# A graph layer with experts: four edge chunks per loop turn, degrees one tile on, sums kept in PSUM, split ahead of the tile

## The edit

The diff does six things. (1) The edge loops take four chunks a turn, with bounds halved, a ring of 4 turns, and on VectorE one `tensor_tensor` comparison with broadcast operands in place of two (now four chunks' worth) `tensor_scalar`; `masked` becomes fp16. (2) The key-value products accumulate in two PSUM banks that are opened by a product with zeros; they are copied once at the end by two engines. (3) The degrees of a tile are computed after the features of the next one, with two buffers for `h_b`, `sum_hi`, `sum_lo` and `pdeg`; the bias is added apart, and the aggregation takes the last tile's low part late. (4) The bias is loaded ahead of the first adjacency tile. (5) Products with zeros that nobody reads are put on TensorE at the start (18 and 10) and at the end of routing (14). (6) The first expert's split of gate and up weights is halved, one half ahead of the first token tile.

```diff
+def keep_busy(pe, scr, bank, n):
+    for _ in range(n):
+        pe.matmul(bank[:, 0:HALF], scr["zero"][:, 0:P], scr["zero"][:, :].unsqueeze(1).to_broadcast([P, 4, P]), start=True, stop=True)
+QUADS = (NPAIR + 1) // 2
+HELD = 2 * QUADS
...
+            act.wait_ge(kv_mm, C)
+            nc.scalar.copy(kvT[:, half(0)], bank[6][:, :])
-            def add_kv(m):
-                for h in range(2):
-                    dve.wait_ge(kv_mm, m + 1)
-                    dve.wait_ge(kv_added, 2 * m + h + 1)
-                    nc.vector.tensor_tensor(kvT[:, half(h)], kvT[:, half(h)], bank[6 + h][:, :], ALU.add).then_inc(kv_added, 1)
+            dve.wait_ge(kv_mm, C)
+            nc.vector.tensor_copy(kvT[:, half(1)], bank[7][:, :])
+                link(nc.vector.tensor_scalar(bounds[:, :, :], bounds[:, :, :], 1, None, ALU.logical_shift_right))
...
-                pe.wait_ge(kv_added, 2 * m + 2)
+                if m == 0:
+                    for h in range(2):
+                        pe.matmul(bank[6 + h][:, :], zero[:, :], zero[:, :].unsqueeze(1).to_broadcast([P, 4, P]), start=True, stop=False)
                 for j in range(C):
-                    i = mm3(..., True, True)
+                    i = mm3(..., False, False)
             pe.wait_ge(scr["go"], 1)
+            keep_busy(pe, scr, bank[7], 18)
             turn_x(0)
+            keep_busy(pe, scr, bank[7], 10)
...
-        HOT = 8
+        HOT = 4
-        masked = sb("p2_masked", [EC, NCH], F32)
-        row = sb("p2_row", [EC, HOT, 2, FOLD], BF16)
+        masked = sb("p2_masked", [EC, 2 * HELD], F16)
+        row = sb("p2_row", [EC, HOT, 4, FOLD], BF16)
...
-                        for j in range(2):
-                            i = nc.vector.tensor_scalar(pick(row, at, j), nodes[:, :], masked2[:, bass.ds(p, 1), j], None, ALU.is_equal)
-                        i.then_inc(hot_ready, 1)
+                        both = [EC, 4, FOLD]
+                        nc.vector.tensor_tensor(row[:, bass.ds(at, 1), :, :].rearrange("p o j i -> p (o j) i"), nodes[:, :].unsqueeze(1).to_broadcast(both),
+                                                masked2[:, bass.ds(p, 1), :].rearrange("p o j -> p (o j)").unsqueeze(2).to_broadcast(both), ALU.is_equal).then_inc(hot_ready, 1)
-                        for j in range(2):
-                            m = pe.matmul(a[:, 0:FOLD], pick(col, p, j), pick(row, at, j), start=False, stop=False)
+                        for j in range(4):
+                            m = pe.matmul(a[:, 0:FOLD], pick(quad, p, j), pick(row, at, j), start=False, stop=False)
...
+            sp.dma_start(bias[:, :], io["gb"].to_broadcast([T, D])).then_inc(bias_in, 16)
             load_degree(0)
-            sp.dma_start(bias[:, :], io["gb"].to_broadcast([T, D])).then_inc(bias_in, 16)
...
+            degree_sum(0, 0)
+            dve.wait_ge(bias_in, 16)
+            with dve.Fori(0, NT // 2 - 1) as i:
                 for b in range(2):
-                    tile(2 * i + b, b)
+                    add_bias(2 * i + b, b)
+                    degree_sum(2 * i + b + 1, 1 - b)
+                    scale(2 * i + b, b)
...
-            degree(0)
             features(1, 1, first=True)
-            degree(1)
-            with pe.Fori(1, NT // 2) as i:
+            degree(0, 0)
+            with pe.Fori(1, NT // 2 - 1) as i:
                 for b in range(2):
                     features(2 * i + b, b)
-                    degree(2 * i + b)
+                    degree(2 * i + (b - 1), 1 - b)
...
                 for j in range(NT):
+                    if j == last:
+                        pe.wait_ge(lo_done, 2 * NT)
+                        pe.matmul(pagg[h][:, :], counts(at_hi[:, t % 2, :], j), hs_lo[:, j, col], start=False, stop=False)
                     m = pe.matmul(pagg[h][:, :], counts(at_hi[:, t % 2, :], j), hs_hi[:, j, col], start=False, stop=j == NT - 1)
...
             down(first + 3)
+            keep_busy(pe, scr, pgu1, 14)
...
+            split_gu(0, range(C // 2))
             x_high(0)
-            split_gu(0)
+            split_gu(0, range(C // 2, C))
```

More of the change, by code:

```diff
@@ L159, in project_kv @@
         sem = ctx.sem
-        col, pad = scr["col"], 4 * (NPAIR * T - 8 * D)
+        col, pad = scr["col"], 4 * (HELD * T - 8 * D)
         x_tail = sb("p1_x_tail", [P, 6 * D], F32)
-        assert nc.lookup_mloc(x_tail).addr == nc.lookup_mloc(col).addr + 4 * NPAIR * T
+        assert nc.lookup_mloc(x_tail).addr == nc.lookup_mloc(col).addr + 4 * HELD * T
         xT_hi, xT_lo = at("p1_xT_hi", [P, 2, C * T], F32R, col, pad), at("p1_xT_lo", [P, 2, C * T], F32R, col, pad + 8 * D)
@@ L199, in project_kv @@
         t_mm, t_hi_done, t_lo_done = sem("p1_t_mm"), sem("p1_t_hi_done"), sem("p1_t_lo_done")
-        kv_mm, kv_added = sem("p1_kv_mm"), sem("p1_kv_added")
+        kv_mm = sem("p1_kv_mm")
         edges_in, iotas, edge_step, inside_ready, counted = sem("p1_edges_in"), sem("p1_iotas"), sem("p1_edge_step"), sem("p1_inside_ready"), sem("p1_counted")
@@ L361, in t_low @@
                     nc.vector.tensor_tensor(t_lo[:, m % 2, half(h)], bank[2 * (m % 2) + h][:, :], t_hi[:, m % 2, half(h)].bitcast(F32), ALU.subtract).then_inc(t_lo_done, 1)
-            def add_kv(m):
-                for h in range(2):
-                    dve.wait_ge(kv_mm, m + 1)
-                    dve.wait_ge(kv_added, 2 * m + h + 1)
-                    nc.vector.tensor_tensor(kvT[:, half(h)], kvT[:, half(h)], bank[6 + h][:, :], ALU.add).then_inc(kv_added, 1)
-            for h in range(2):
-                nc.vector.memset(kvT[:, half(h)], 0.0).then_inc(kv_added, 1)
             norm_stats(0, 0)
@@ L450, in edge_bounds, with no_column @@
                 link(nc.vector.tensor_tensor(nearest[:, :], nearest[:, :], before[:, :], ALU.min))
+                link(nc.vector.tensor_scalar(last[:, :], last[:, :], 1.0, None, ALU.add))
                 link(nc.vector.tensor_copy(bounds[:, 0, :], nearest[:, :]))
                 link(nc.vector.tensor_copy(bounds[:, 1, :], last[:, :]))
+                link(nc.vector.tensor_scalar(bounds[:, :, :], bounds[:, :, :], 1, None, ALU.logical_shift_right))
+            def no_column(c):
+                nc.vector.memset(col[:, c, :, :], 0.0)
             def columns(a, z):
@@ L472, in _ @@
                     columns(a, z)
-            add_kv(C - 1)
+                if m == C - 2:
+                    no_column(NPAIR)
+            dve.wait_ge(kv_mm, C)
+            nc.vector.tensor_copy(kvT[:, half(1)], bank[7][:, :])
         @block.tensor
@@ L520, in products @@
                 pe.wait_ge(k_lo_done, m + 1)
-                pe.wait_ge(kv_added, 2 * m + 2)
+                zero = scr["zero"]
+                if m == 0:
+                    for h in range(2):
+                        pe.matmul(bank[6 + h][:, :], zero[:, :], zero[:, :].unsqueeze(1).to_broadcast([P, 4, P]), start=True, stop=False)
                 for j in range(C):
-                    i = mm3(pe, bank[6 + j // 4][:, tile(j % 4)], t_hi[:, m % 2, tile(j)], t_lo[:, m % 2, tile(j)], k_hi[:, m % 2, tile(j)], k_lo[:, m % 2, tile(j)], True, True)
+                    i = mm3(pe, bank[6 + j // 4][:, tile(j % 4)], t_hi[:, m % 2, tile(j)], t_lo[:, m % 2, tile(j)], k_hi[:, m % 2, tile(j)], k_lo[:, m % 2, tile(j)], False, False)
+                if m == C - 1:
+                    for h in range(2):
+                        i = pe.matmul(bank[6 + h][:, 0:2], zero[:, :], zero[:, 0:2], start=False, stop=True)
                 i.then_inc(kv_mm, 1)
             pe.wait_ge(scr["go"], 1)
+            keep_busy(pe, scr, bank[7], 18)
             turn_x(0)
+            keep_busy(pe, scr, bank[7], 10)
             for t in range(NT):
@@ L626, in pairs @@
         def pairs(eng, b):
-            lo_ = eng.value_load(scr["bounds"][0:1, 0, b:b + 1], min_val=0, max_val=NPAIR - 1)
-            hi_ = eng.value_load(scr["bounds"][0:1, 1, b:b + 1], min_val=1, max_val=NPAIR)
+            lo_ = eng.value_load(scr["bounds"][0:1, 0, b:b + 1], min_val=0, max_val=QUADS - 1)
+            hi_ = eng.value_load(scr["bounds"][0:1, 1, b:b + 1], min_val=1, max_val=QUADS)
             return lo_, hi_
@@ L852, in _ @@
                 dve.reg_mov(taken, 0)
-                masked2 = masked[:, :].rearrange("p (k j) -> p k j", j=2)
+                masked2 = masked[:, :].rearrange("p (k j) -> p k j", j=4)
                 def block_rows(n):
@@ L860, in block_rows @@
                         dve.wait_ge(hot_ready, dve.snap(taken))
-                    link(nc.vector.scalar_tensor_tensor(masked[:, :], dst[:, :], float(n * T), src[:, :], ALU.is_ge, ALU.mult))
-                    link(nc.vector.scalar_tensor_tensor(masked[:, :], dst[:, :], float(n * T + T), masked[:, :], ALU.is_lt, ALU.mult))
+                    link(nc.vector.scalar_tensor_tensor(masked[:, 0:NCH], dst[:, :], float(n * T), src[:, :], ALU.is_ge, ALU.mult))
```

(98 more changed lines are left out.)

3 lines of the change are left out of this document (removed).

## The computation

```python
edge_index = jnp.stack([src, dst])                  # 20000 edges, sorted by dst; 1250 nodes
xn = _layernorm(x, axis=-1)                         # [1250, 1024], float32
x = x + gnn(xn) + mix(xn)                           # the two below
x = x + ffn(_layernorm(x, axis=-1))
# gnn: h = xn @ W.T + b; the edges with self loops; deg counts the rows
#      out[row] += deg[row]**-0.5 * deg[col]**-0.5 * h[col]
# mix: kv = k.T v per head (16 heads of 64); (q kv / 8) @ W_o.T
# ffn: top 4 of 8 routed experts (1024 -> 512 -> 1024, silu gate) + a shared expert
```

## The kernel as it stood

| what | value |
|---|---|
| median of 3 runs | 1698.44 us (1695.91 to 1699.75) |
| the profiled execution | 1700.57 us, span 1698.8 us, mean granted TensorE clock 0.965 |
| PE busy | 1570.3 us (92%), 7374 matmuls |
| PEld busy | 1275.2 us (75%) |
| DVE busy | 754.0 us (44%), 1631 instructions |
| ACT busy | 461.2 us (27%) |

### One profiled run, no edit

One profiled execution on the slowest core, in us unless ns is written; L12 is line 12 of the kernel. 1 busy time (PEld: TensorE's weight loads), 2 busy tenths in 40 slices (PEclk: granted clock), 3 DMA queues, 4 the chain that ended last, 5 costly groups with the idle time before them and its releaser, 6 DMA issues. The chain is left out here.

```text
span 1698.8 us, 22618 instructions
## 1 busy us (share of the span) xinstructions
PE 1570.3 (92%) x7374; PEld 1275.2 (75%) x7375; DVE 754.0 (44%) x1631; ACT 461.2 (27%) x888; POOL 227.1 (13%) x440
## 2 busy tenths in 40 slices
PE   6999948887699999999997999999999999999996
PEld 5878826664588787877775888888888888888884
DVE  8456955444466234545556133241424333152421
ACT  3331114222122201133334132231323232141411
POOL 3211100000000000000000112221221212222221
PEclk9999958997899999999998999999999999999998
DMA  7501141333345656222255235262544354252222
GB/s 285 190 25 38 38 173 56 94 107 139 120 156 201 245 188 237 87 103 109 75 199 210 50 86 175 57 203 60 149 113 148 110 146 121 56 191 62 56 56 55
DMA packets 77902, 211.04 MB, mean 124 GB/s; under 512 B 7032, under 2 KB 30328, under 8 KB 77840
## 3 DMA queue, kind: packets, MB, share of 16 engines
q1 hardware_dynamic: 63696, 160.88, 26.7%
q0 software_dynamic: 14144, 49.36, 13.0%
HBM read 152.76 MB, written 59.51 MB: 125 GB/s over the span
## 5 line engine op out<-in xcount | busy, mean ns | idle before, releaser
L2081 DVE TENSOR_TENSOR p_a<-p_sg,p_u 128x512 f32<-128x512 f32 x43 | 29.6, 688 | 342.5 <-PE p_u L117 342.5
L115 PE MATMUL p_y<-p_d_hi,p_aT_lo 128*128 128x512 f32 x364 | 147.3, 405 | 1.9 <-DVE p_aT_lo L2091 1.4
L115 PE MATMUL p_g<-p_gu_hi,p_xT_lo 128*128 128x512 f32 x344 | 140.5, 408 | 5.1 <-DVE p_gu_lo L2065 3.1
L117 PE MATMUL p_y<-p_d_hi,p_aT_hi 128*128 128x512 f32 x364 | 142.7, 392 | 0.0
L116 PE MATMUL p_y<-p_d_lo,p_aT_hi 128*128 128x512 f32 x364 | 142.3, 391 | 0.0
L117 PE MATMUL p_g<-p_gu_hi,p_xT_hi 128*128 128x512 f32 x344 | 135.5, 394 | 0.0
L116 PE MATMUL p_g<-p_gu_lo,p_xT_hi 128*128 128x512 f32 x344 | 135.1, 393 | 0.0
L117 PE MATMUL p_u<-p_gu_hi,p_xT_hi 128*128 128x512 f32 x344 | 134.0, 389 | 0.0
L116 PE MATMUL p_u<-p_gu_lo,p_xT_hi 128*128 128x512 f32 x344 | 133.9, 389 | 0.0
L115 PE MATMUL p_u<-p_gu_hi,p_xT_lo 128*128 128x512 f32 x344 | 133.9, 389 | 0.0
L77 ACT COPY spare<-spare 1x1 f32<-1x1 f32 x126 | 23.8, 189 | 348.2 <-PE p_g L117 164.0
(11 more groups left out here) (380 smaller groups left out, 3452.7 us busy)
## 6 DMA issues: line engine op xcount, KB each, us to landing
gu_raw<-in_gate_up SPq DMA_DIRECT2D x64, 512.0 KB, 6.2
d_raw<-in_down SPq DMA_DIRECT2D x32, 512.0 KB, 6.8
p_x<-in_x SPq DMA_DIRECT2D x20, 512.0 KB, 5.3
xT_hi_ring<-xT_hi SPq DMA_DIRECT2D x20, 512.0 KB, 3.7
xT_lo_ring<-xT_lo SPq DMA_DIRECT2D x20, 512.0 KB, 4.6
AT_hi<-p_hi SPq DMA_DIRECT2D x10, 640.0 KB, 3.3
p_deg_at<-AT_hi SPq DMA_DIRECT2D x10, 640.0 KB, 4.0
p_at_hi<-AT_hi SPq DMA_DIRECT2D x10, 640.0 KB, 4.7
```

What stands on the lines that cost most here:

```text
L115: pe.matmul(out, lhs_lo, rhs_hi, start=start, stop=False)
L117: return pe.matmul(out, lhs_hi, rhs_hi, start=False, stop=stop)
L2081: nc.vector.tensor_tensor(a[:, :], sg[:, :], pu[:, :], ALU.mult).then_inc(a_done, 1)
```

## Forecast, written ahead of the run

The prediction took TensorE (92% busy) to bound the kernel and counted its idle time. Its terms, 8.5 + 5 + 8 + 2.5 + 2, made 26 us less, of which it took 24: 1674 us, range 1658 to 1688.

## On the chip

Change in run time: -1.4%.

The changed kernel takes 1675.32 us (median of 4 runs, 1671.04 to 1677.72) against 1697.99 us before (median of 4 as well): a ratio of 0.9864, 95% interval 0.9840 to 0.9888, or 22.7 us less. The profiled execution took 1677.72 us, its span is 1674.8 us, and the mean granted clock 0.971 (0.965 before).

A forecast was written before the change was run, and what follows sets the result against it.

The forecast's parts named there:

- Degrees: Features stage and aggregation: 11.8 us wait goes, next tile's load about 5 us late; 7 plus 1.5, 8.5 us less.
- Key-value sums: Key-value products: the 4.4 us wait on the additions goes, one serial copy comes at the end; 5 us less.
- Edge loop: Edge loop: four chunks a turn save one TensorE issue gap in two; counted as 8 us less.
- its own rival: Edge loop: VectorE may not allow the saving; two comparisons, 0.6 us busy, have about 0.48 us of issue behind them.
- the ceiling of 16 us: Edge loop: at most 0.39 us of TensorE gap saved for each of about 40 turns, 16 us.
- the strongest way to end slower: Edge loop: 1.5 us comparison plus 0.56 us issue, 49 turns cost 100 us against 75; kernel 1703 us; chance of slower 0.04.
- Experts: Start of experts: half of VectorE's 9.17 us split, 4.6 us, moves ahead, filler delays the stage; 2.5 us less.
- Products with zeros at the start: Kernel start: filler on TensorE gains 2 us by the clock it warms, an estimate.

## Review

### Why the prediction came close, and which of its steps missed

The forecast was 1674 us and the kernel took 1675.3, 22.7 us less than before. That the sum came so close was luck: its terms were off by up to 5.4 us, some too large and some too small, and 2.8 us of the gain belong to none of them. The main cause of the gain is that TensorE no longer waits for VectorE ahead of the key-value sums and the degrees: with the sums put back in SBUF alone the kernel took 1683.3 us, 7.9 us more, and with the features stage alone put back (degrees ahead of the features, the old order of the bias load and of the aggregation) 1682.6 us, 7.3 us more. These two are 15.2 of the 22.7 us, as far as they add up. The forecast counted idle time; about half of what went was busy time. The 42 added products with zeros, 12.7 us themselves, hide that; without them TensorE's busy time fell from 1570 to about 1559 us.

**Degrees, said to be 8.5 us with the next tile's load about 5 us late: the mechanism held, its size only in part.** The stage alone put back cost 7.3 us. The load did become the new wait, 5.16 us, as it stands in the queue behind the tiles for the degree sums. With that load moved ahead of them the wait was gone and the kernel took 1669.2 us, 6.1 us less, so the late load costs nearly as much as the new order brings. But the features were to start at once and bring 7 us, and the aggregation 1.5. The features began behind 2.14 us of issue, and the two traces give 3.3 us up to their end and 1.0 in the aggregation. Four other traces with the same features code have 1.8 to 3.6 us more up to there, as the load is 2.6 to 4.7 us late in them. Another 1.6 us came in routing, whose code is untouched: seven products behind the same gap of 1.95 us ran at the lower clock before and at the higher after. With the features stage put back routing was as long as before, 249.3 us against 247.7, so these 1.6 us are in the 7.3. What decides them was not found.

**Key-value sums, said to be 5 us: too small.** They were worth 7.9. The step counted the wait (4.4 us) and a copy, and left out what TensorE does behind a wait. With the additions back, the 24 products after the 4.39 us wait started 0.21 us apart instead of 0.11, which is 2.4 us: TensorE had gone idle and ran on at the lower of its two levels, 1.2 GHz (granted clock 0.50 over 216 to 221.5 us; 1.00 over 208 to 213.5 us in the changed kernel, where the same products run). The Trainium skill, "TensorE: Matmul & The Clock Gate", Part 1, says that the clock is the lower one by default and that activity releases it. The trace agrees, with 0.41 us for a product behind the wait and 0.28 us for the same one without it.

**Edge loop, said to be 8 us: mis-sized, and by its own rival.** With two chunks a turn put back the kernel took 1677.9 us, only 2.6 us more (the intervals overlap; the traces give 2.8). The halved gap was there: TensorE's waits for issue went from 14.9 to 2.0 us (the ceiling of 16 us that the step named for half the gaps was more than all of them held). The price of the comparison came out near the forecast, 1486 ns for 1280 elements against 1.5 us, though the rate it was taken from, 790 elements in 982 ns, gives 1.59; and its issue overlapped. What failed is that the saved gap would reach the end. VectorE takes 1.42 us for four chunks and TensorE then waits for rows: 18.1 us against 13.2 before, and the difference stands ahead of the first turn of a tile (11.8 us against 7.2), where the first product now needs the rows of four chunks instead of two. And where a tile's edges end sooner, TensorE waits for the next tile's self-loop row: before the last tile the gap grew from 2.0 to 5.2 us, because VectorE was still splitting weights. Inside the tiles the new loop saves 9.1 us against the old one in the same kernel; between them 6.4 us go back. Of these, 2.8 lie between the second and the third tile, where about a dozen products ran at the lower clock in the changed kernel and fewer in the two with another edge loop. In two other kernels with the changed loop this stretch is 1.3 us shorter than in the changed one, so the 2.8 us are not shown to be the loop's; what decides them is not settled.

With four chunks a turn but four comparisons the kernel took 1666.2 us, 9.1 us less than the changed one and 11.7 less than with two chunks a turn. Four comparisons of 320 elements take 0.94 us and their issue 0.24, so 1.18 us a turn, and the waits for rows between turns fell from 6.2 to 0.9 us. The gain lay in the longer turn, and the single comparison took most of it away. The forecast named that comparison as the strongest way to end slower, with 1.5 + 0.56 us a turn and 100 us for 49 turns against 75 before; the issue did not stay behind it, and 49 turns at 1.42 us are 70 us. The 75 do not follow from the rows either: 45.5 us busy and 42.6 us of issue are 88.

**Experts, said to be 2.5 us: failed.** The lead shrinks from 24.9 us at the first transpose to 24.1 us at the last product: a loss of 0.8, and of 0.3 to 0.8 in all seven traces with the new order. Half of the split was to run ahead of the stage, but the stage begins for ScalarE and TensorE at the same moment (881.71 and 881.73 us). The half split therefore stands before the token tile: four casts of 3.88 us in all, and the tile's split begins 3.77 us after the transposes start, where it began 1.12 us after them before. TensorE's first product waits 5.88 us for the tile's low part; before, it waited 2.97 us for that of the weights. No run put the old order back, so the loss is read from the traces alone. The forecast also feared that the products with zeros at the end of routing would delay the stage. They did not: without them the stage still began 5.2 us after the last real product, and the kernel took 1673.7 us, within its uncertainty of the changed one.

**Products with zeros at the start, estimated at 2 us: 2.9 by the trace,** not undone alone. The first Gram product starts at 16.78 us instead of 18.33, and at the higher clock; before, nine of 512 columns started 0.43 us apart instead of 0.23.

The parts add up to 7.9 + 7.3 + 2.6 + 2.9 - 0.8 = 19.9 of 22.7 us; 2.8 us remain unassigned. The traces point to the edge stretch: it is 8.7 us shorter than before, and with the old loop put back still 5.9 us. Of these, 3.7 lie between the second and the fourth tile, where 24 products started 0.4 to 0.5 us apart before and 8 with the old loop put back, at the lower clock. What decides that was not found either.

### What to carry to other kernels

When a loop's gap on one engine is shortened, look at the engine that feeds it: the saving lasts only up to that engine's turn. So lengthen the turn without changing to a dearer instruction. Work that is moved "ahead" of a stage gains nothing if nothing of that stage can start earlier; look for the instruction that starts first, and for what it waits. Price a wait of TensorE at its length plus the slower products behind it, and follow each removed wait to the next load that will be late.

### What the runs showed of the hardware

- One comparison with both inputs broadcast, fp16, takes 1486 ns for 128 x 1280 elements, about 1.16 ns an element. Four comparisons with a scalar operand, 320 elements each, take 0.94 us together. The Trainium skill, "Vector Engine (DVE) Microarchitecture Reference", section 5.1, says that an element read 16 times over as an input of a two-input operation with 2-byte operands runs at the base rate, one element a cycle. The trace agrees, with an element read 320 times: the two-input instruction with contiguous bf16 inputs takes 983 ns for 1580 elements, half as long for each.
- A VectorE turn whose loop bounds come from memory costs 0.33 us of issue beside its work with two comparisons a turn and 0.24 us with four; behind the one long comparison it does not show: five run back to back in 7.10 us.
- Fourteen products with zeros in front of eight transposes cut these from 1.94 to 1.06 us (granted clock 1.00 over them, 0.50 without the zeros), so products with zeros do hold the clock up.
